# Eleven split blocks instead of ten in the first column group of a graph aggregation, with its first 20 tiles reordered

**Trace summary.** One profiled execution on the slowest core, in us unless ns is written; L12 is line 12 of the kernel. 1 busy time (PEld: TensorE's weight loads), 2 busy tenths in 40 slices (PEclk: granted clock), 3 DMA queues, 4 the chain that ended last, 5 costly groups with the idle time before them and its releaser, 6 DMA issues.

```text
span 790.8 us, 14894 instructions
## 1 busy us (share of the span) xinstructions
PE 783.2 (99%) x4728; PEld 689.9 (87%) x4728; DVE 762.0 (96%) x687; ACT 524.8 (66%) x858; POOL 557.9 (71%) x285
## 2 busy tenths in 40 slices
PE   9999999999999999999999999999999999999998
PEld 7888999999888888888888888888888888888886
DVE  7999989888999999999999999999999999999998
ACT  5899988886665556566576656655667655665562
POOL 4433333332386889999959669999996768999994
PEclk9999999999999999999999999999999999999999
DMA  9999999999999999999999999999999999999991
GB/s 354 388 404 412 385 358 348 334 342 345 329 348 336 356 374 361 354 365 365 363 340 343 336 333 402 356 363 353 360 370 335 342 343 350 398 368 360 352 345 54
DMA packets 51825, 277.27 MB, mean 351 GB/s; under 512 B 4368, under 2 KB 18448, under 8 KB 19024
## 3 DMA queue, kind: packets, MB, share of 16 engines
q1 hardware_dynamic: 51792, 276.84, 95.3%
HBM read 272.63 MB, written 4.19 MB: 350 GB/s over the span
## 4 chain that ended last, share of the span: by engine, by line
PE 85%; DVE 7%; issue 3%; DMA 3%; ACT 1%; SPq 0%; POOL 0%; DVEq 0%; ACTq 0%
PE sums L880 56%; PE sums L856 28%; DVE sums L649 3%; DMA adj_raw<-in_adj_dram 3%; DVE adj_lo L631 2%; DVE x_sb L673 1%; PE sums L922 1%; PE sums L937 0%; SPq L220 0%; DMA x_sb<-in_x_dram 0%; ACT adj_hi L378 0%; ACT h_all L363 0%; ACT h_all L346 0%; ACT h_fixed L383 0%; DVE stats L581 0%
## 5 line engine op out<-in xcount | busy, mean ns | idle before, releaser
L295 POOL TENSOR_TENSOR deg_pool<-deg_pool,adj_raw 128x512 f32<-128x512 f32 (+1 forms) x252 | 531.0, 2107 | 207.3 <-DVE adj_lo L631 120.4
L378 ACT ACTIVATE adj_hi<-adj_raw 128x1536 fp32r<-128x1536 f32 (+1 forms) x256 | 366.9, 1433 | 244.3 <-PE sums L880 233.4
L631 DVE TENSOR_TENSOR adj_lo<-adj_raw,adj_hi 128x1536 fp32r<-128x1536 f32 (+1 forms) x256 | 437.2, 1708 | 20.7 <-ACT adj_hi L378 18.6
L880 PE MATMUL sums<-adj_hi,h_fixed 128*128 128x512 f32 (+1 forms) x1536 | 411.3, 401 | 1.4 <-ACT h_fixed L383 1.3
L856 PEld LDWEIGHTS sums<-h_all,adj_raw 128*128 128x128 f32 x2304 | 291.9, 191 | 19.3 <-issue 0.8
L880 PEld LDWEIGHTS sums<-adj_hi,h_fixed 128*128 128x128 f32 x1536 | 265.5, 189 | 44.4 <-ACT h_fixed L383 1.3
L649 DVE TENSOR_TENSOR sums<-adj_raw,sums 128x1024 f32<-128x1024 f32 x248 | 302.2, 1219 | 0.1
L856 PE MATMUL sums<-h_all,adj_raw 128*128 (+1 forms) x2304 | 298.6, 275 | 0.5 <-DMA adj_raw<-in_adj_dram 0.3
L880 PE MATMUL sums<-adj_lo,h_fixed 128*128 128x512 f32 (+1 forms) x768 | 212.0, 383 | 0.3
L880 PEld LDWEIGHTS sums<-adj_lo,h_fixed 128*128 128x128 f32 x768 | 139.8, 188 | 30.3 <-DVE adj_lo L631 1.8
L383 ACT ACTIVATE h_fixed<-h_all 128x256 fp32r (+1 forms) x254 | 101.3, 402 | 0.0
(11 more groups left out here) (48 smaller groups left out, 104.7 us busy)
## 6 DMA issues: line engine op xcount, KB each, us to landing
adj_raw<-in_adj_dram SPq DMA_DIRECT2D x256, 1024.0 KB, 5.8
out_dram<-x_sb SPq DMA_DIRECT2D x3, 1024.0 KB, 8.6
x_sb<-in_x_dram SPq DMA_DIRECT2D x2, 768.0 KB, 9.7
x_sb<-in_x_dram SPq DMA_DIRECT2D x3, 384.0 KB, 12.6
out_dram<-x_sb SPq DMA_DIRECT2D x6, 128.0 KB, 1.9
x_sb<-in_x_dram SPq DMA_DIRECT2D x1, 256.0 KB, 2.8
out_dram<-x_sb SPq DMA_DIRECT2D x1, 256.0 KB, 2.4
x_sb<-in_x_dram SPq DMA_DIRECT2D x1, 0.5 KB, 9.5
```

What stands on the lines that cost most here:

```text
L295: nc.gpsimd.tensor_tensor(part, part, adj_cols, ALU.add).then_inc(pool_added, 1)
L378: nc.scalar.activation(adj_hi[:, s, 0:split_cols(g)], adj_raw[:, slot(g, i, k, RAW), 0:split_cols(g)], ACT.Copy).then_inc(hi_ready, 1)
L631: nc.vector.tensor_tensor(adj_lo[:, s, 0:cols], adj_raw[:, raw, 0:cols], adj_hi[:, s, 0:cols].bitcast(F32), ALU.subtract).then_inc(lo_read ...
L880: mm = nc.tensor.matmul(sums[:, SPLIT_BANK0 + b, 0:w], weights, moving[:, s, c:c + w], start=first and p == 0, stop=last and p == 2, skip_ ...
```

**Old kernel.**

| | before |
|---|---|
| median of three runs | 792.51 us (792.27 to 792.83) |
| the profiled execution | 792.61 us, span 790.8 us |
| TensorE matmul, busy | 783.2 us (99%) |
| TensorE weight load, busy | 689.9 us (87%) |
| VectorE, busy | 762.0 us (96%) |
| ScalarE, busy | 524.8 us (66%) |
| GpSimd, busy | 557.9 us (71%) |
| DMA | 277.27 MB, 351 GB/s on average |
| granted TensorE clock | 0.999 of full speed |

**Computes.**

```python
def reference(x, adj):                 # x: 8192 x 128, adj: 8192 x 8192, float32
    h = relu(layernorm(x))             # per row, eps 1e-5
    inv_deg = 1.0 / adj.sum(axis=0)    # infinite values become 0
    return x + (adj.T @ h) * inv_deg[:, None]
```

**Modification.** Group 0 has 11 split and 5 whole blocks (3 and 2 in the two PSUM banks, so the copy of the whole sums is two instructions, and one inverse runs over all whole blocks after two reciprocals). GpSimd sums the degrees of 3 blocks of group 0 instead of 2, so VectorE's share stays 8 blocks. In the loop over group 0's later tiles GpSimd waits for the tile's landing and the previous degree sum of VectorE, where it waited for this tile's subtraction. Tile 6 lands in a seventh place, `scratch`, which later serves as `split_sums` and `deg_seen`; the other tiles move on by one slot. x arrives in 11 parts instead of 8, the first being 2 tiles instead of 4. Chunks 0 and 1 of h are made in halves of three tiles. ScalarE copies tile 0's degrees instead of VectorE. The written-out orders of the first 20 tiles are new on each engine.

```diff
-    SPLIT = (10, 12, 12, 12)
+    SPLIT = (11, 12, 12, 12)
-    PER_BANK = tuple(w // WHOLE_BANKS for w in WHOLE)
+    PER_BANK = tuple((-(-w // 2), w // 2) for w in WHOLE)
-    POOL_BLOCKS = (2, 4, 4, 4)
+    POOL_BLOCKS = (3, 4, 4, 4)
+    EXTRA = RAW
-    x_parts = [0, HEAD] + [HEAD + RAW * n for n in (1, 2, 3, 5, 7, ITERS)]
+    x_parts = [0, HALF, HEAD] + [HEAD + RAW * n for n in (1, 2, 3, 4, 5, 6, 8, ITERS)]
...
-        split_sums = sb("split_sums", [P, MAX_COLS])
+        scratch = sb("scratch", [P, GROUP_COLS])
+        split_sums = scratch[:, 0:MAX_COLS]
+        deg_seen = scratch[:, MAX_COLS:GROUP_COLS].rearrange("p (j c) -> p j c", c=P)
...
+        def raw_slot(g, i, k):
+            return slot(g, i, k, RAW) if ahead_of_extra(g, i, k) else (slot(g, i, k, RAW) - 1) % RAW
+        def raw_tile(g, i, k, c0, c1):
+            return scratch[:, c0:c1] if is_extra(g, i, k) else adj_raw[:, raw_slot(g, i, k), c0:c1]
...
             def add_degrees(g, i, k):      # GpSimd
-                if g == 0:
+                if g == 0 and (i is None or isinstance(i, int)):
                     pool.wait_ge(lo_ready, unit(g, i, k) + 1)
                 else:
-                    pool.wait_ge(adj_landed[slot(g, i, k, RAW)], 16 * uses(g, i, k))
+                    wait_landed(pool, g, i, k)
                     wait_back(pool, deg_added, g, i, k, 1)
+                    if g == 0 and k == RAW - 1:
+                        wait_chunk(pool, h_ready, i + 1)
...
             round_adj(0, None, 0)          # ScalarE
+            nc.scalar.activation(degree_sums(0), raw_tile(0, None, 0, pool_cols(0), split_cols(0)),
+                                 ACT.Copy).then_inc(deg_added, 1)
+            round_adj(0, None, 1)
             act.wait_ge(relu_ready, 1)
...
-            act.wait_ge(shift_ready, 1)
-            normalise(0, 0, RAW // 2)
             round_and_fix(0, None, 3)
-            normalise(0, RAW // 2, RAW)
-            act.wait_ge(relu_ready, 2)
-            round_h(0)
+            normalise_half(0, 0)
+            round_half(0, 0)
             iteration_0()
...
-            dve.wait_ge(x_landed[1], 16)   # VectorE
-            chunk_stats(0)
-            dve.wait_ge(stats_ready, 1)
-            chunk_moments()
-            head_scale(0)
-            split_adj(0, None, 1)
-            add_degrees(0, None, 0)
+            split_adj(0, None, 1)
+            second_half_lo()
+            dve.wait_ge(x_landed[2], 16)
+            half_stats(0, 0)
+            half_moments(0, 0)
+            half_stats(0, 1)
             split_adj(0, None, 2)
+            half_moments(0, 1)
+            split_adj(0, None, 3)
             add_degrees(0, None, 1)
+            half_h_lo(0, 0)
```

More of the change, by code:

```diff
@@ L48, in build_gnn_kernel @@
     ITERS = TILES // RAW
+    EXTRA = RAW
     assert D == P and RAW == 6 and RING == 3 and HEAD == 4
     assert all(-(-s // PER_ROUND) == ROUNDS for s in SPLIT) and SPLIT_BANK0 + ROUNDS == WHOLE_BANK0
-    assert all(n * WHOLE_BANKS == w and n * SUM_W <= BANK for n, w in zip(PER_BANK, WHOLE))
+    assert all(n[0] * SUM_W <= BANK for n in PER_BANK)
     assert all((s - n) * P <= 2 * BANK for s, n in zip(SPLIT, POOL_BLOCKS))
@@ L68, in build_gnn_kernel @@
     HALF = HEAD // 2
-    x_parts = [0, HEAD] + [HEAD + RAW * n for n in (1, 2, 3, 5, 7, ITERS)]
-    stretches = [(2, 3), (3, 5), (5, ITERS - 2)]
-    x_stretches = [(2, 4), (4, ITERS)]
+    x_parts = [0, HALF, HEAD] + [HEAD + RAW * n for n in (1, 2, 3, 4, 5, 6, 8, ITERS)]
+    stretches = [(2, 3), (3, 4), (4, 6), (6, ITERS - 2)]
+    x_stretches = [(3, 5), (5, ITERS)]
     adj_tiles = adj.rearrange("(t p) e -> p t e", p=P)
@@ L144, in build_gnn_kernel @@
         head_lo_ready = sem("head_lo_ready")
+        half_var_ready = sem("half_var_ready")
+        half_rstd_ready = sem("half_rstd_ready")
+        half_shift_ready = sem("half_shift_ready")
+        half_relu_ready = sem("half_relu_ready")
+        half_rounded_ready = sem("half_rounded_ready")
+        half_h_ready = sem("half_h_ready")
         stats_ready = sem("stats_ready")
@@ L169, in slot, with is_extra, ahead_of_extra, wait_landed @@
             return (g * TILES + (k if i is None else HEAD + k)) % slots
[L171 to L175, removed]
+        def is_extra(g, i, k):
+            return g == 0 and isinstance(i, int) and tile_of(i, k) == EXTRA
+        def ahead_of_extra(g, i, k):
+            return g == 0 and (i is None or isinstance(i, int) and tile_of(i, k) < EXTRA)
+        def raw_slot(g, i, k):
+            return slot(g, i, k, RAW) if ahead_of_extra(g, i, k) else (slot(g, i, k, RAW) - 1) % RAW
+        def raw_tile(g, i, k, c0, c1):
+            return scratch[:, c0:c1] if is_extra(g, i, k) else adj_raw[:, raw_slot(g, i, k), c0:c1]
+        def wait_landed(eng, g, i, k):
+            if is_extra(g, i, k):
+                eng.wait_ge(extra_landed, 16)
+            elif ahead_of_extra(g, i, k):
+                eng.wait_ge(adj_landed[raw_slot(g, i, k)], 16)
+            else:
+                loads = ((g * TILES + k - 1) // RAW + 1 if i is None
+                         else (g * TILES + HEAD + k - 1) // RAW + i + 1)
+                eng.wait_ge(adj_landed[raw_slot(g, i, k)], 16 * loads)
         def wait_back(eng, semaphore, g, i, k, back):
@@ L192, in wait_scale, with wait_half, half_places @@
             eng.wait_ge(semaphore, i + 1)
+        def wait_half(eng, first_ready, ready, c, n):
+            if n == 0:
+                eng.wait_ge(first_ready, c + 1)
+            else:
+                eng.wait_ge(ready[0], c + 1 + ready[1])
+        var_chunks, rstd_chunks, shift_chunks = (var_ready, 0), (rstd_ready, 0), (shift_ready, 0)
+        relu_chunks, rounded_chunks, h_chunks = (relu_ready, 1), (rounded_ready, 1), (h_ready, 1)
+        def half_places(n):
+            return slice(n * RAW // 2, (n + 1) * RAW // 2)
         def wait_fixed(eng, g, i, k):
@@ L218, in load_adj @@
             def load_adj(g, i, k):
-                s = slot(g, i, k, RAW)
-                sp.dma_start(adj_raw[:, s, :],
+                landed = extra_landed if is_extra(g, i, k) else adj_landed[raw_slot(g, i, k)]
+                sp.dma_start(raw_tile(g, i, k, 0, GROUP_COLS),
                              adj_tiles[:, tile_of(i, k), g * GROUP_COLS:(g + 1) * GROUP_COLS]
-                             ).then_inc(adj_landed[s], 16)
+                             ).then_inc(landed, 16)
             def reload(g, i, k0, k1):
                 for k in range(k0, k1):
-                    wait_back(sp, multiplied, g, i, k, RAW)
-                    wait_back(sp, deg_added, g, i, k, RAW)
-                    wait_back(sp, pool_added, g, i, k, RAW)
+                    if not ahead_of_extra(g, i, k) and not is_extra(g, i, k):
+                        first_round = g == 0 and isinstance(i, int) and tile_of(i, k) <= EXTRA + RAW
+                        back = RAW + 1 if first_round else RAW
+                        wait_back(sp, multiplied, g, i, k, back)
+                        wait_back(sp, deg_added, g, i, k, back)
+                        wait_back(sp, pool_added, g, i, k, back)
                     load_adj(g, i, k)
@@ L238, in _ @@
             load_x(1)
-            reload(0, None, 1, HEAD)
+            reload(0, None, 1, 2)
             load_x(2)
+            reload(0, None, 2, HEAD)
             reload(0, 0, 0, 2)
             load_x(3)
-            reload(0, 0, 2, RAW)
+            reload(0, 0, 2, 3)
             load_x(4)
-            reload(0, 1, 0, RAW)
+            reload(0, 0, 3, RAW)
+            reload(0, 1, 0, 1)
+            load_x(5)
+            reload(0, 1, 1, 4)
+            load_x(6)
+            reload(0, 1, 4, RAW)
+            reload(0, 2, 0, 1)
+            load_x(7)
+            reload(0, 2, 1, RAW)
             for n, (i0, i1) in enumerate(x_stretches):
-                load_x(5 + n)
+                load_x(8 + n)
                 with sp.Fori(i0, i1) as i:
@@ L306, in chunk_scale, with half_scale @@
                                         ALU.mult).then_inc(shift_ready, 1)
+            def half_scale(c, n):
+                places = half_places(n)
+                wait_half(pool, half_var_ready, var_chunks, c, n)
+                if c == 0:
+                    pool.wait_ge(relu_ready, 1)
+                else:
+                    wait_half(pool, half_relu_ready, relu_chunks, c - 1, n)
+                nc.gpsimd.tensor_tensor(rstd[:, places], var_eps[:, places], minus_half[:, places],
+                                        ALU.pow).then_inc(rstd_ready if n else half_rstd_ready, 1)
+                wait_half(pool, half_rstd_ready, rstd_chunks, c, n)
+                nc.gpsimd.tensor_tensor(shift[:, places], neg_mean[:, places], rstd[:, places],
+                                        ALU.mult).then_inc(shift_ready if n else half_shift_ready, 1)
             nc.gpsimd.memset(identity[:, :], 0.0).then_inc(constants_set, 1)
@@ L313, in _, with head_rstd @@
```

(116 more changed lines are left out.)

127 lines of the change are left out of this document (65 added, 62 removed).

**Forecast.** TensorE was taken to set the pace from about 25 us. Gains of 2.2 + 1.0 + 0.6 less 0.3 (handover) and 0.3 (stalls) gave 3.2 us off 792.5: 789.3 us, range 787.0 to 792.2.

**Outcome.** About level: a run takes 0.43% more time than it did.

The kernel became slower: 796.07 us, median of six runs (795.66 to 796.76), beside 792.67 us for the kernel before; the ratio is 1.0043 with a 95% interval of 1.0032 to 1.0054. The profiled execution took 796.76 us, the longest of the six; its span is 795.0 us, against 790.8 us before.

A forecast was written before the change was run, and what follows sets the result against it.

The forecast's parts named there:

- The later tiles: Group 0's 44 later tiles: one more split block takes 0.05 us per tile off TensorE's path, 2.2 us in all.
- can only fill holes: First 20 tiles: the new order fills TensorE's gaps at 15 to 25 and 60 to 80 us; 0.6 us gained.
- The strongest way to slower: Group 0: GpSimd's earlier start stretches VectorE's subtraction 0.2 us, VectorE paces at 3.10 us; about 794.5 us; slower 0.11.
- One microsecond for the first 20 tiles: First 20 tiles: one more split block, at 0.05 us less per tile on TensorE's path, gains 1.0 us.
- The handover to group 1: Passage from group 0 to group 1: two more transposes and some small ScalarE work cost 0.3 us.
- VectorE's work per tile: Group 0: 128 columns more raise VectorE from 2.73 to 2.89 us per tile, under 3.00; 0.3 us off for stalls.

**Why the prediction was wrong.**

The prediction was 789.3 us, faster; the kernel took 796.07 us, 0.43% slower (interval 0.32 to 0.54). The main cause of the loss is the redrawn order of the first 20 tiles with what came along with it, not the eleventh block: all of the change but the block took 797.59 us against 792.6, a ratio of 1.0067 (1.0051 to 1.0084), while eleven blocks in the old order took 793.28, a ratio of 1.0008 (0.9999 to 1.0018) that is not told from 1.

- **The later tiles: right.** It counted 0.05 us for each tile of group 0 past the twentieth, 2.2 us in all. A tile fell from 3.09 to 3.03 us by the starts of tiles (it had put them at 3.05 and 3.00), and tiles 24 to 64 took 121.2 us instead of 123.5: 2.3 us.
- **The redrawing "can only fill holes": this step failed.** It took the order of work for something that can fill gaps of TensorE but open none, and put 0.6 us on the gain side. In the trace TensorE was 0.1 us ahead at tile 12 and 6.4 us behind at tile 17. Two waits end there, both made by the order. VectorE's degree sums are put behind the statistics of h and then stay three tiles behind the subtractions, so slots come free late: no load of adj goes out between 26.8 and 35.0 us, the DMA engines are 44% busy at 41 to 43 us, and tile 17 lands at 64.5 us. And GpSimd makes the scale of h's third chunk two tiles later than before, where its last step lies beside VectorE's subtraction and takes 1.41 us instead of 0.20; ScalarE waits 1.45 us for it.
- **The two waits had to go together.** With the degree sums alone moved up, the kernel took 794.88 us; with the third chunk's scale alone sooner, 795.98; with both, 793.66. In the profiles TensorE's tile 17 went from 69.8 to 64.0 us with both, where the single moves had brought it to 68.8 and 70.0. The times alone do not show that the gains more than add (the ratios with the sums moved, 1.0015 to 1.0038, and with both, 1.0007 to 1.0026, overlap), and the single moves were profiled in their longest executions. One reason why the sums alone gave little stands in the trace: they pushed the chunk's scale onto a subtraction, and ScalarE's wait for it grew from 1.45 to 3.33 us.
- **A third wait is the change in GpSimd's gate.** The strongest way to slower, as the prediction told it, named this gate: GpSimd, started on VectorE's previous degree sum, would stretch the subtraction by 0.2 us and VectorE would pace group 0 at 3.10 us. The stretching did not happen: the subtraction took 1627 ns with the new gate and 1638 ns with the old one put back, and the pace was 3.03 us. What the gate did was hold back the scale of the next chunk, because the degree sum that it waits for came late. Putting the old gate back on top of the two moves gave 792.78 us, a ratio of 0.9995 (0.9985 to 1.0005), level with the kernel before. From the ratio with the two moves alone, 1.0016 (1.0007 to 1.0026), that is a small step; the profile bears it out with tile 24 at 85.7 us instead of 87.6.
- **One microsecond for the first 20 tiles: wrong too.** The prediction priced the block there by TensorE's products alone. With eleven blocks in the old order TensorE was 0.6 us behind the kernel before at tile 20 and 1.2 behind at tile 30. It waited for what the others feed it: in group 0 2.0 us for ScalarE's `h_fixed` and 1.3 for VectorE's `adj_lo`, where it had waited 1.3 and nothing. The block added to GpSimd's sum makes its next step, the power for the next chunk's scale, start just behind VectorE's subtraction instead of just ahead of it; it then takes 2.72 us instead of 1.33, and ScalarE waits up to 2.71 us for the scale. The kernel with all three waits mended does the same and stands 0.9 us behind at tile 30 and 0.6 ahead at tile 64. It loses the rest behind group 0, which may be the scatter of single profiles.
- **The clock added 1.5 us to the profiled execution.** After the stalls at 60 to 66 us the granted clock stood at 0.50, the lower of its two levels, from 66 to 69 us, and nine products took 1.5 us more. In the profiles of the kernels that start tile 17 by 66 us it did not fall there. It is not the cause of the loss: two executions of the changed kernel with a mean granted clock of 0.999, as in the profile before, took 795.66 and 795.89 us.
- **Small terms.** The handover to group 1, put at 0.3 us, can't be told from scatter: from the first tile of group 1 to the end the changed kernel and the one before took 582.3 us each, and the other profiles of kernels with eleven blocks 582.6 to 583.2. VectorE's work per tile, forecast at 2.89 us, is 2.92 (48.11 of 50 us at 3.03 us per tile), and past tile 24 it costs no stall to speak of.

The parts of the loss are told by single profiles of each kernel, the sum by the timed runs. What else in the redrawn order cost or helped (the seventh slot, the smaller parts of x, ScalarE's copy for tile 0) was not tried singly. Together these stand in the kernel that came out level, at a ratio of 0.9995 beside 1.0008 for eleven blocks in the old order, so no gain from filled holes is shown.

**What to carry to other kernels.**

When a change reorders the work of an engine, follow each buffer from its last reader back to the load that waits for it: work that no one downstream needs soon, as a running sum, can still be the last reader that frees the slot. In a start-up phase price a change by the engines that feed the one that sets the later pace, and look at which instructions of two engines it brings side by side. And when two waits end within a microsecond or two of each other, moving one proves little, and can lengthen the other: mend both together before a theory is dropped.

**What the runs showed of the hardware.**

GpSimd's sum of 384 columns took 1.02 us beside VectorE's degree sum, which reads one operand from PSUM, and 2.3 to 2.4 us when it began together with VectorE's subtraction, which reads two from SBUF. The subtraction paid nothing for it: 1627 ns on average with GpSimd's sum beside it, and 1638 with the old gate, where that sum comes after it. In the steady part of the changed kernel the two start 0.1 us apart and GpSimd ends 0.9 us after VectorE does (timelines of VectorE and GpSimd):

```profile
120.05 1.61 DVE L746 TENSOR_TENSOR adj_lo<-adj_raw,adj_hi 128x1408 fp32r<-128x1408 f32 x1
...
120.14 2.39 POOL L354 TENSOR_TENSOR deg_pool<-deg_pool,adj_raw 128x384 f32<-128x384 f32 x1 [0.35 <-DVE sums L764]
```

GpSimd's small steps show the same to 0.1 us. `rstd` on 128x6 elements took 2.72 or 2.73 us in all 15 cases in which it began 0.07 to 0.09 us after a subtraction did (eleven blocks in the old order, and both moves with the old gate). It took 1.33 us when it began 0.07 us or more ahead of one or had none beside it, and once, 0.06 us ahead, 2.88. From 28 us on, a `shift` that began during a subtraction ended 0.05 to 0.07 us after it, in every profile. So a sum that is 0.3 us longer can cost the step behind it 1.4 us. It goes the other way too. VectorE's `neg_mean` on 128x6 elements took 0.16 us, but 0.90 us at 71.52 us, where GpSimd's sum had begun 0.15 us before it: both ended at 72.4 us.

The Trainium skill, page "SBUF — State Buffer", section "Who interferes with whom", states that VectorE and GpSimd contend only for a pair of ports that they share and that is an exclusive lock, that a VectorE instruction with two SBUF inputs contends with a GpSimd instruction that reads SBUF, and that issue order decides who blocks; by that, the engine that starts second pays. The traces agree for the subtraction, with 1.02 against 2.39 us on GpSimd and no difference on VectorE.

A stall of TensorE in the same tiles did not always bring the clock down: it fell for some 3 us in the profile of the changed kernel and stayed at 1.00 in that with ten blocks in the new order, where TensorE's two waits were 1.21 and 2.08 us instead of 1.09 and 2.68. Why is not shown.
